# Attention over sorted edges: one row of 625 edges per partition in place of runs of 32

### What is the reference?

```python
x = x + conv3x3(group_norm(x), mixed_weight)          # 32 images, 64 channels, 16x16
t = tokens(x)                                         # 8192 tokens of 64
# attention on a graph: 5000 nodes, 80000 edges, 8 heads of 8; q = layer_norm(t)
src, dst = edge_index
score = exp(clip(sum(k[src] * q[dst], -1) / sqrt(8), -5, 5))
wV = segment_sum(v[src] * score, dst)
Z  = segment_sum(score, dst)
t  = t + wV / (Z + 1e-6)
# gate from a second graph (262144 edges among the tokens), then 4 experts, top 2
t  = t + experts(layer_norm(t), gate(layer_norm(t), edge_index_2))
```

### Which lines change?

Each partition now owns one row of 625 neighbouring sorted edges (128 x 625 = 80,000), and a chunk is a stretch of 32 columns of all rows; the first chunk has 17 edges behind 15 empty columns. What a row's stretch leaves at its last column is carried into the next chunk on the chip, both the query (`q_last`) and the sums (from `a_sum` into the first column of `a_msg`). So the per-chunk fetch of queries is left out, except once for the first chunk, and only 128 rows are joined at the end. The joined sums (`a_car`) are fetched for each node with one-hot matmuls in fp32 in place of 40 indirect DMAs. The amount of sort placed with each chunk goes from 14.5 to 17.5 in the kernel's own units, and the joining is placed behind the whole sort. The kv tiles are waited for by VectorE ahead of the first product, no longer by ScalarE.

```diff
-FIRST_CHUNK, SORT_EACH, LAY_TAKES, WEIGH_TAKES, TAILS_AFTER, CARRIES_AFTER = 60.0, 14.5, 4.5, 1.0, 4.0, 10.0
+FIRST_CHUNK, SORT_EACH, LAY_TAKES, WEIGH_TAKES = 60.0, 17.5, 4.5, 1.0
...
-    sort_for(TAILS_AFTER)
     order.append(("tails", None))
-    sort_for(CARRIES_AFTER - TAILS_AFTER)
+    sort_for(BIG)
     order.append(("carries", None))
-    sort_for(BIG)
# GpSimd: gathers
             with pool.Fori(1, A_CHUNKS // 2) as it:
                 for b in range(2):
-                    pool.wait_ge(a_idx_in[b], it * 48 + 48)
+                    pool.wait_ge(a_idx_in[b], it * 32 + idx_count(b))
                     pool.wait_ge(a_used, it * 2 + (b - 1))
                     pool.sem_inc(waits_carried, 1)
                     a_gather(b)
-                    a_gather_first(b)
...
             pool.wait_ge(a_car_out, 16)
-            for n, piece in enumerate(A_PIECES):
-                for t in tiles_of(piece, A_NEAR):
-                    gather_rows(a_before[:, t, :], d_ac, a_nodes.cidx, t).then_inc(a_before_in[n], 16)
# TensorE: joining and fetching
+            def a_spread_rows(n):
+                if n >= 2:
+                    pe.wait_ge(a_hot_set, n - 1)
+                for k in range(4):
+                    t = 4 * n + k
+                    last = nc.tensor.matmul(ps[4 + n % 2][:, k * P:(k + 1) * P], bc(a_before_row[:, t:t + 1], [P, P]), ident16, start=True, stop=True)
+                last.then_inc(a_spread, 1)
+
+            def a_fetch(n):
+                pe.wait_ge(a_hot_set, n + 1)
+                if n >= 2:
+                    pe.wait_ge(a_before_set, n - 1)
+                for k in range(4):
+                    last = nc.tensor.matmul(ps[6 + n % 2][:, k * A_F:(k + 1) * A_F], a_hot[n % 2][:, k * P:(k + 1) * P], a_car, start=True, stop=True)
+                last.then_inc(a_fetched, 1)
...
+            pe.wait_ge(a_car_taken, 1)
+            for n in range(2):
+                a_spread_rows(n)
+            for n in range(A_NEAR // 4):
+                a_fetch(n)
+                if n + 2 < A_NEAR // 4:
+                    a_spread_rows(n + 2)
# ScalarE: lay
-                nc.scalar.copy(by_f[:, :, 1:], q_seed[b].rearrange("p j f -> p f j")[:, :, 1:])
-                nc.scalar.copy(a_go.rearrange("p (f j) -> p f j", j=A_RUN), bc(a_nst[:, None, :], [P, HALF_F, A_RUN]))
-                act.wait_ge(kv_in[b], (c // 2 + 1) * 16 * (A_RUN + 1))
-                nc.scalar.copy(by_f[:, :, 0], q_first[b]).then_inc(a_laid, 1)
+                for cols in (slice(1, A_RUN),) if c else (slice(1, A_SKIP), slice(A_SKIP + 1, A_RUN)):
+                    nc.scalar.copy(by_f[:, :, cols], q_seed[b].rearrange("p j f -> p f j")[:, :, cols])
+                if c == 0:
+                    act.wait_ge(kv_in[0], kv_count(0))
+                    nc.scalar.copy(by_f[:, :, A_SKIP], q_first)
+                nc.scalar.copy(a_go.rearrange("p (f j) -> p f j", j=A_RUN), bc(a_nst[:, None, :], [P, HALF_F, A_RUN])).then_inc(a_laid, 1)
# VectorE: lay, score, weighted_sum
             def lay(c):
...
+                if c >= 1:
+                    step(tt(a_cont, d_[:, 0:1], a_last.bitcast(I32), ALU.is_equal))
+                V.tensor_copy(a_last.bitcast(I32), d_[:, A_RUN - 1:])
                 tt(a_nst[:, 1:], d_[:, 1:], d_[:, :-1], ALU.is_equal).then_inc(a_flags, 1)
             def score(c):
                 dve.wait_ge(a_laid, c + 1)
...
+                if c >= 1:
+                    step(V.scalar_tensor_tensor(q_fm.rearrange("p (f j) -> p f j", j=A_RUN)[:, :, 0], q_last, a_cont, q_seed[c % 2][:, 0, :],
+                                                ALU.mult, ALU.add))
                 for half in range(2):
                     at = slice(half * HALF_F * A_RUN, (half + 1) * HALF_F * A_RUN)
                     step(V.tensor_tensor_scan(q_edge, a_go, q_fm[:, at], 0.0, ALU.mult, ALU.add))
+                    V.tensor_copy(q_last[:, half * HALF_F:(half + 1) * HALF_F], q_edge.rearrange("p (f j) -> p f j", j=A_RUN)[:, :, A_RUN - 1])
+                    if half == 0:
+                        dve.wait_ge(kv_in[c % 2], kv_count(c))
...
                 if c >= 1:
+                    m_, s_ = (x.rearrange("p (f j) -> p f j", j=A_RUN) for x in (a_msg, a_sum))
+                    step(V.scalar_tensor_tensor(m_[:, :, 0], s_[:, :, A_RUN - 1], a_cont, m_[:, :, 0], ALU.mult, ALU.add))
                     dve.wait_ge(a_rows_set, c)
# VectorE: joining
+            def a_before_hot(n):
+                dve.wait_ge(a_spread, n + 1)
+                if n >= 2:
+                    dve.wait_ge(a_fetched, n - 1)
+                ts(a_hot[n % 2], ps[4 + n % 2][:, :], node[:, 0:1], ALU.is_equal).then_inc(a_hot_set, 1)
...
+            for n in range(A_NEAR // 4):
+                a_before_hot(n)
...
             dve.wait_ge(a_ends_in, 16 * A_NEAR)
+            dve.wait_ge(a_before_set, A_NEAR // 4)
```

More of the change, by code:

```diff
@@ L45 @@
 A_CHUNKS = 20
-A_USED = A_CHUNKS * P * A_RUN
-A_RUNS = A_CHUNKS * P
+A_LEN = A_EDGES // P
+A_HEAD = A_LEN - (A_CHUNKS - 1) * A_RUN
+A_SKIP = A_RUN - A_HEAD
+A_SEEDS = A_CHUNKS * P * A_RUN
+assert P * A_LEN == A_EDGES and 0 < A_HEAD <= A_RUN
 G_EDGES = 262144
@@ L199, in build @@
         d_q = dram("d_q", (TOKENS, CH), F32)
[L200 to L203, removed]
+        d_qseed = dram("d_qseed", (A_SEEDS, CH), F32)
+        d_as = dram("d_as", (A_EDGES, A_F), F32)
+        d_ac = dram("d_ac", (P, A_F), F32)
         d_h = dram("d_h", (TOKENS, G_ROW), F32)
@@ L300, in build @@
         ln_var = small[:, 320:384]
-        run_prev = small[:, 384:416]
-        run_cont = small[:, 416:448]
+        a_ends_of = small[:, 384:396].bitcast(I32)
+        a_full, a_cont, a_last = (small[:, 396 + n:397 + n] for n in range(3))
+        q_last = small[:, 544:544 + CH]
+        a_before_row = small[:, 416:416 + NT // 2].bitcast(F16)
         first = r.at
@@ L316, in build @@
         a_didx = [r.take(A_RUN, I32) for _ in range(2)]
-        a_fidx = [r.take(4, I32) for _ in range(2)]
+        a_fidx = r.take(4, I32)
         mid = r.at
@@ L333, in build @@
         q_seed = [a.take(A_RUN * CH).rearrange("p (j f) -> p j f", f=CH) for _ in range(2)]
-        q_first = [a.take(CH) for _ in range(2)]
+        q_first = a.take(CH)
         q_fm = a.take(CH * A_RUN)
@@ L342, in build @@
         a2 = Region(first)
[L343 to L347, removed]
+        a_tail = a2.take(A_F)
+        a_fullT = a2.take(P)
+        a_carT = a2.take(P)
+        a_car = a2.take(A_F)
+        a_hot = [a2.take(4 * P) for _ in range(2)]
+        assert a2.at <= first + NT // 2 * P
+        a2 = Region(first + 10560)
         a_end = a2.take(NT * A_F).rearrange("p (i f) -> p i f", f=A_F)
@@ L453, in build @@
         found = [[sem(f"found{k}_{n}") for n in range((3, 4)[k])] for k in range(2)]
-        last_set, last_shifted, cont_set, cont_out = sem("last_set"), sem("last_shifted"), sem("cont_set"), sem("cont_out")
+        far_sum_in, far_sum = sem("far_sum_in"), sem("far_sum")
         root_in, root_out, y_set, q_out, q_scattered = (sem(n) for n in ("root_in", "root_out", "y_set", "q_out", "q_scattered"))
         far_set, far_scattered, far_found, far_ends_in = (sem(n) for n in ("far_set", "far_scattered", "far_found", "far_ends_in"))
-        a_before_in = [sem(f"a_before_in{n}") for n in range(len(A_PIECES))]
+        a_spread, a_hot_set, a_fetched, a_before_set = (sem(n) for n in ("a_spread", "a_hot_set", "a_fetched", "a_before_set"))
         g_end_in = [sem(f"g_end_in{n}") for n in range(len(G_PIECES))]
@@ L469, in build @@
         a_rows_out = [sem(f"a_rows_out{b}") for b in range(2)]
-        a_tail_in, a_tail_turned, a_tail_taken, a_carried, a_car_turned, a_car_taken, a_car_out, a_ends_in = (
-            sem(n) for n in ("a_tail_in", "a_tail_turned", "a_tail_taken", "a_carried", "a_car_turned", "a_car_taken",
+        a_row_ends_in, a_tail_set, a_tail_turned, a_carried, a_car_turned, a_car_taken, a_car_out, a_ends_in = (
+            sem(n) for n in ("a_row_ends_in", "a_tail_set", "a_tail_turned", "a_carried", "a_car_turned", "a_car_taken",
                              "a_car_out", "a_ends_in"))
@@ L496, in bc, with kv_count, idx_count @@
             return ap.to_broadcast(shape)
+        def kv_count(c):
+            return 16 * (A_RUN * (c // 2 + 1) - (A_SKIP - 1) * (c % 2 == 0))
+        def idx_count(c):
+            return 32 * (c // 2 + 1) + 16 * (c % 2 == 0)
         def chunk_count(it, b, per, n):
@@ L529, in _ @@
             zq = d_qseed.rearrange("(p n) f -> p (n f)", p=P)
-            per = A_USED // P * CH
+            per = A_SEEDS // P * CH
             for n in range(0, per, 8192):
@@ L540, in _ @@
                 sp.dma_start(out.rearrange("(p j) -> p j", p=P), src.bitcast(I32)).then_inc(a_list_out, 16)
[L541 to L547, removed]
-            sp.wait_ge(a_list_out, 48)
[L550 to L553, removed]
+            src_l, dst_l, dstq_l = (x[0:A_EDGES].rearrange("(p n) -> p n", p=P) for x in (d_asrc, d_adst, d_adstq))
```

(134 more changed lines are left out.)

45 lines of the change are left out of this document (15 added, 30 removed).

### What did one profiled run look like?

How to read it: one execution, slowest core, us unless ns; L and a number is a source line. 1 busy time by engine, 2 the same in 40 slices (tenths; PEclk the granted TensorE clock), 3 DMA queues, 4 the chain that set the end, 5 groups by cost and what they waited for, 6 DMA issues and landing times.

```text
span 3731.2 us, 34097 instructions
## 1 busy us (share of the span) xinstructions
PE 1319.3 (35%) x12544; PEld 1057.9 (28%) x12544; DVE 1953.7 (52%) x3113; ACT 539.5 (14%) x640; POOL 1694.5 (45%) x1690
## 2 busy tenths in 40 slices
PE   5650000000000001133138655555555555555436
PEld 3320000000000001121014444444444444444435
DVE  8786687838757778860001144444444444444516
ACT  1110022212222221000002111111111111111102
POOL 0006767765757765767730333333333333333240
PEclk9765555555555555555555577777777777777657
DMA  9002133322322322250140011111111111111000
GB/s 324 28 0 72 33 106 109 96 66 81 96 73 93 105 83 52 70 85 8 17 122 11 5 16 16 16 16 16 16 16 16 16 16 16 16 16 16 22 6 23
DMA packets 145718, 187.41 MB, mean 50 GB/s; under 512 B 84844, under 2 KB 103982, under 8 KB 139166
## 3 DMA queue, kind: packets, MB, share of 16 engines
q1 hardware_dynamic: 91494, 121.72, 10.4%
q0 software_dynamic: 54080, 63.61, 9.3%
HBM read 97.32 MB, written 87.92 MB: 50 GB/s over the span
## 4 chain that ended last, share of the span: by engine, by line
issue 40%; PE 19%; DVE 17%; another core or an unknown queue 10%; POOL 9%; ACT 2%; DMA 1%; SPq 1%; DVEq 0%; POOLq 0%; ACTq 0%
PE psum L1006 11%; DVE arena L1316 9%; POOL arena L683 9%; DVE arena L1319 3%; PE psum L967 2%; PE psum L979 2%; PE psum L889 2%; DVE arena L1805 1%; DVE arena L1854 1%; PE psum L803 1%; DMA arena<-d_gdrow 1%; PE psum L996 1%; SPq L523 0%; ACT arena L1158 0%
## 5 line engine op out<-in xcount | busy, mean ns | idle before, releaser
L683 POOL DMA_INDIRECT arena<-d_h,arena x668 | 632.4, 947 | 1045.3 <-DMA arena<-d_gdrow 845.8
L1316 DVE TENSOR_TENSOR arena<-arena 128x512 f32<-128x512 f32 (+17 forms) x1333 | 854.2, 680 | 294.8 <-ACT arena L1122 91.7
L1006 PE MATMUL psum<-arena 128*128 128x128 bf16 x10080 | 721.7, 230 | 612.7 <-issue 549.9
L1006 PEld LDWEIGHTS psum<-arena 128*128 128x128 bf16 x10080 | 638.6, 103 | 685.1 <-issue 621.2
L683 POOL DMA_INDIRECT arena<-in_kv,arena x640 | 639.1, 999 | 306.8 <-issue 209.1
L1319 DVE TENSOR_SCALAR arena<-arena 128x512 bf16<-128x512 f16 (+9 forms) x1067 | 308.3, 350 | 739.7 <-ACT arena L1222 660.4
L803 PE MATMUL psum<-arena 128*128 128x128 f32 (+3 forms) x444 | 102.6, 406 | 1225.5 <-issue 869.9
L803 PEld LDWEIGHTS psum<-arena 128*128 128x128 f32 (+3 forms) x444 | 80.9, 211 | 1248.2 <-issue 880.1
L1316 DVE TENSOR_TENSOR arena<-psum,arena 128x512 f32<-128x512 f32 (+2 forms) x179 | 167.9, 946 | 440.6 <-remote 285.8
L967 PE MATMUL psum<-arena 128*128 128x64 f32 x512 | 125.3, 427 | 300.6 <-issue 131.0
L967 PEld LDWEIGHTS psum<-arena 128*128 128x128 f32 x512 | 113.8, 327 | 393.7 <-issue 229.2
(11 more groups left out here) (184 smaller groups left out, 1423.1 us busy)
## 6 DMA issues: line engine op xcount, KB each, us to landing
d_gs<-arena SPq DMA_DIRECT2D x32, 768.0 KB, 3.4
d_as<-arena SPq DMA_DIRECT2D x20, 1152.0 KB
d_qseed<-arena SPq DMA_DIRECT2D x5, 4096.0 KB, 29.5
arena<-d_qseed SPq DMA_DIRECT2D x20, 1024.0 KB
arena<-d_h,arena POOLq DMA_INDIRECT x668
arena<-in_kv,arena POOLq DMA_INDIRECT x640
d_adseed<-arena SPq DMA_DIRECT2D x1, 4096.0 KB, 29.2
arena<-d_adseed SPq DMA_DIRECT2D x17, 128.0 KB
```

Source lines behind the costliest of these rows:

```text
L683: return pool.indirect_dma_start(out, None, table, bass.IndirectOffsetOnAxis(index[:, t:t + 1], 0))
L1006: last = nc.tensor.matmul(ps[2 + turn_of(b, m)][:, k * PICK_W:(k + 1) * PICK_W], pick_hot[turn_of(b, m)][:, t, k * P:(k + 1) * P], h_split ...
L1316: return V.tensor_tensor(o, a_, b_, op)
```

### How fast was the old version?

| | |
|---|---|
| median of 3 runs | 3731.68 us |
| profiled execution, its time | 3732.98 us |
| its span | 3731.2 us |
| PE / PEld busy | 1319.3 (35%) / 1057.9 (28%) us |
| DVE (VectorE) busy | 1953.7 us (52%) |
| ACT (ScalarE) busy | 539.5 us (14%) |
| POOL (GpSimd) busy | 1694.5 us (45%) |
| mean granted TensorE clock | 0.617 of full speed |

### What was expected?

The prediction took GpSimd and VectorE, and the hand-over between them, to bound the changed stretch. A shorter loop and 60 us earlier sort end gave 85 us off, about 10 given back: 3,645 us, range 3,595 to 3,695.

### What happened to the run time?

Change in run time: +2.1%.

The changed kernel takes 3809.57 us (median of 9 runs, 3802.57 to 3833.24) against 3735.24 us for the kernel before (10 runs): a ratio of 1.0211, 95% interval 1.0189 to 1.0232. It is about 74 us slower, where 3,645 us and a faster kernel were forecast. The profiled execution took 3821.2 us, and its span is 3819.3 us.

A forecast was written before the change was run, and what follows sets the result against it.

The forecast's parts named there:

- The extra sort fits into VectorE's idle time: Chunk loop: 3 us more sort per chunk, 60 us in all, leave the stretch behind the loop; VectorE has 250 us idle.
- 26 us of small operations: Chunk loop: some five small VectorE operations added to every chunk, estimated at 1.3 us each chunk, fitting into idle time.
- The loop gets 25 to 30 us shorter: Chunk loop: the query fetch of every chunk is removed, about 24 us of it in the loop; loop 25 to 30 us shorter.
- The one-hot rounds cost 20 us: After the loop: ten rounds of one-hot matmuls and compares, estimated at 20 us, stand ahead of the normalisation.
- gave back 10 us: Behind the rounds: about 10 us added to the forecast time for the later start of the experts.
- The 60 us of carry fetches come off the path: After the last chunk: 40 carry fetches removed, 60 us, so GpSimd starts the second search as early as the sort allows.
- The other side: Slower kernel: extra sort and small operations make VectorE limit each chunk, rounds delay experts; about 3,764 us, chance 0.06.
- less 85: Start of the second search, which all later GpSimd work follows: 85 us earlier, from shorter loop and earlier sort end.

### Why the forecast of a faster kernel was wrong

**The main cause.** While GpSimd issues gathers without a pause, short sequences of TensorE go many times slower than by themselves, and the change put two pieces of work there. The first are the ten rounds that fetch the joined sums (in each, four matmuls spread row numbers, VectorE compares them, four matmuls fetch, ScalarE copies): behind the whole sort they ran beside the 64 gathers of the second search and took 101 us in place of 23. The second is the sort: 3 units more of it with each chunk took 55 us off the stretch behind the chunk loop and made the loop 89 us longer (917 us with 14.5 in the changed kernel, 1006 with 17.5). With the search held back until the rounds were done the kernel took 3762.56 us; with the sort amount back at 14.5 it took 3778.42; with both 3726.67, against 3809.57 as changed and 3733.81 for the kernel before beside that run. Those two edits undo the whole loss.

**"The extra sort fits into VectorE's idle time" failed.** The forecast added up busy times: 250 us idle in the loop, so 60 us of sort and 26 us of small operations fit. Both sizes were right (the rest of the sort fell by 63 us; with an equal amount of sort VectorE's busy time in the loop rose by 23 us, 686 to 709), but the sort filled none of the idle time. From 14.5 to 17.5 in the changed kernel VectorE's busy time in the loop rose by 51 us (709 to 761) and its idle time by 38 more (208 to 245). In the kernel before, with this one number changed, they rose by 53 and 23, the loop from 940 to 1016 us, and the time from 3733.81 to 3805.54 us: the sort amount does it, not the carried columns. Steps of the sort are turned by TensorE and copied by ScalarE, and VectorE waits for them with the chunk behind it in its program. With 17.5 the loop holds 192 blocks to turn in place of 160; four of them took 11.2 us in the slow stretches and 0.86 in the fast ones, and the loop had 21 slow fours, before 15. That the gathers slow the turns within the loop is inferred from the rounds and from a later stage (last section); no run took the gathers away there.

**"The loop gets 25 to 30 us shorter" was right by itself.** With the sort amount left at 14.5 the new loop takes 917 us against 940, 23 us less. No run separates what gave them: the change leaves out one query fetch and one index load per chunk, but it also fetches 15 tiles of keys and values fewer and moves the wait for them from ScalarE to VectorE.

**"The one-hot rounds cost 20 us" was right for the rounds alone and wrong for their place.** With GpSimd quiet they take 22 to 23 us, beside its gathers 101. The forecast also took the search's gathers, which start as soon as the sort is done, for the only path, and gave back 10 us for what waits behind the rounds: VectorE had to do the rounds, then the normalisation, then the count of what the search had gathered. GpSimd's wait for that count rose from 15.02 to 102.94 us.

**"The 60 us of carry fetches come off the path" failed.** The last of them was issued at 1550.25 us, and the search rows were ready at 1549.60: two paths of equal length. To shorten only one of them gives nothing, and the other, the sort, did not get shorter. With 40 indirect DMAs put back in place of the rounds the kernel took 3818.16 us, no better and no worse: VectorE then waited 55.92 us for them behind the sort and later 45.31 us for copies of turned blocks beside the search's gathers.

**The other side was seen and priced too low.** The forecast named a way to a slower kernel, VectorE as the limit of each chunk and late experts, at 3,764 us with a chance of 0.06: 82 us more loop, 60 less sort behind it, 10 for the rounds. The loop and the sort came near to that (66 and 63 us); the rounds cost about 78 us more than by themselves. The forecast's own sum was off as well: 3731.68 less 85 plus 10 is about 3,657 us, not 3,645. The warning stood in the trace of the kernel before, which has turned blocks 11 us apart as well:

```profile
811.76 0.58 ACT L1122 COPY arena<-psum 128x512 f32<-128x512 f32 x1 [10.62 <-issue]
822.96 0.58 ACT L1122 COPY arena<-psum 128x512 f32<-128x512 f32 x1 [10.62 <-issue]
```

These rows are ScalarE's timeline in the kernel before. The rows that the forecast had read show TensorE busy 37 us in the loop's 900, and it has no term for TensorE there.

### What carries over to other kernels?

Idle time in a sum over a stretch is not room for more work in an engine's fixed order: here the added steps came on top of the waits, and those that go through three engines brought waits of their own. Price such steps by the slowest that the trace shows beside the same traffic, not by their busy time, and look for the same instruction at two paces. Before work is moved off a DMA queue onto TensorE, look at what GpSimd issues at the place where it will stand; a wait that keeps the two apart was worth 51 us here. And when two paths end within a microsecond of each other, nothing is gained until both are shorter.

### What was not expected of the hardware?

Short matmul sequences crawl beside a steady run of GpSimd's indirect DMAs: a round of eight matmuls, a compare and a copy took 33 us in place of 2.15, with fp16 fetches 22, and four turned blocks 11.2 in place of 0.86, at the same granted clock of 0.50. The profile counts 12, 8 and 4 matmuls in these three, so each is 2.7 to 2.8 us per matmul.

TensorE's own rows show the crawl in the second graph's stage, where one-hot matmuls pick rows much as the rounds do, and where the kernel before has it as well. GpSimd gathers 36 tiles in a burst, here from 2174.8 to 2219.5 us. The stretch within the burst and the one behind it in the view by stretches, then TensorE's timeline, all of the kernel before:

```profile
2183.00:2219.50 36.50, 5.89 (x26) 2.51 (x27) 0.00 (x0) 0.00 (x0) 27.63 (x30) 0.50 0.15 8
2227.00:2257.00 30.00, 29.04 (x499) 28.86 (x496) 25.97 (x53) 6.85 (x14) 0.00 (x0) 0.96 0.01 2
```

```profile
2199.67 0.27 PE L1006 MATMUL psum<-arena 128*128 128x128 bf16 x1 [2.50 <-issue]
2200.39 0.28 PE L1006 MATMUL psum<-arena 128*128 128x128 bf16 x1 [0.45 <-issue]
2203.17 0.27 PE L1006 MATMUL psum<-arena 128*128 128x128 bf16 x1 [2.51 <-issue]
2205.97 0.27 PE L1006 MATMUL psum<-arena 128*128 128x128 bf16 x1 [2.54 <-issue]
```

Beside the gathers TensorE issued 26 matmuls in 36.5 us, behind them 499 in 30 us; the granted clock, 0.50 against 0.96, can be a factor of 2 of these 23. It waited for nothing that the profile shows, and VectorE and ScalarE stood still. The starts lie 0.72, 2.78 and 2.80 us apart, near 0.70 and four times that. The DMA engines moved only 8 GB/s there, so the amount of data is hardly the reason. All 14 such bursts in this trace look like this (19 to 28 matmuls from 8 us behind the first gather on).

Not every turn beside gathers is slow: the first blocks behind a pause of TensorE are fast, as the ones at 751 us in the changed kernel, amid gathers that run until 802 us. That would fit instructions that reach TensorE slowly and are stored up in a pause, but no run measured this. The instruction queues themselves are nearly idle in the slow rounds. Traffic by queue of the changed kernel, 1570 to 1668 us (packets, MB, share of 16 engines):

```profile
q0 software_dynamic: 2112, 4.27, 14.2%
...
q8 instruction: 1, 0.02, 0.1%
q14 instruction: 1, 0.01, 0.0%
```

The Trainium skill, on the page "Runtime: NRT & Kernel Launch", section "Instruction fetch mechanics", says that the engines' instructions are refilled in blocks of 16 KiB and that crossing into the next block is mostly hidden. The size agrees with the profile of the changed kernel (107 packets of 1.75 MB on q8, 16.4 KB each); one such packet in 98 us does not explain the crawl, whose mechanism stays open.
